# Mixer rows formed in place, block masks of layer 0 on another engine, and LoRA folded into the half-empty chunk of an NF4 feed-forward

**Profiler page.** One profiled execution on the slowest core, in us unless ns is written; L12 is line 12 of the kernel. 1 busy time (PEld: TensorE's weight loads), 2 busy tenths in 40 slices (PEclk: granted clock), 3 DMA queues, 4 the chain that ended last, 5 costly groups with the idle time before them and its releaser, 6 DMA issues.

```text
span 536.3 us, 4518 instructions; the slowest of 8 cores (530.8 to 536.3 us)
## 1 busy us (share of the span) xinstructions
PE 425.7 (79%) x1500; PEld 230.2 (43%) x1500; DVE 331.8 (62%) x447; ACT 301.0 (56%) x366; POOL 200.2 (37%) x127
## 2 busy tenths in 40 slices
PE   0034933039986999974999999999899999999996
PEld 0022422024533445432545555555445555555553
DVE  4689320072578877772689999998999954430000
ACT  0894460014654464443599989897999953421000
POOL 0155100069546759232035545454444522231000
PEclk9999977559999999995999999999999999999999
DMA  5999999670000002254999999889799962000000
GB/s 139 332 306 262 254 240 240 126 194 2 0 1 1 0 0 57 58 136 95 252 264 234 249 252 254 217 201 223 185 237 218 225 154 58 16 1 16 16 17 16
DMA packets 28200, 77.05 MB, mean 144 GB/s; under 512 B 4336, under 2 KB 9840, under 8 KB 28096
## 3 DMA queue, kind: packets, MB, share of 16 engines
q1 hardware_dynamic: 24416, 73.09, 52.7%
q0 software_dynamic: 2608, 3.15, 4.4%
q10 hardware_dynamic: 1152, 0.52, 0.3%
HBM read 77.16 MB, written 2.73 MB: 149 GB/s over the span
## 4 chain that ended last, share of the span: by engine, by line
PE 48%; DMA 2%; SPq 1%; issue 1%; ACT 0%
PE nf_acc L1279 23%; PE nf_acc L1262 21%; PE nf_acc L1297 3%; DMA nf_x<-in_dlb 2%; PE nf_acc L1284 1%; PE nf_acc L1266 1%; SPq L262 0%; SPq L271 0%; PE nf_acc L1288 0%; ACT nf_o L1209 0%; ACT nf_x L1202 0%; ACT nf_lb L1185 0%
## 5 line engine op out<-in xcount | busy, mean ns | idle before, releaser
L305 DVE SCALAR_TENSOR_TENSOR nf_work<-nf_codes,nf_work 128x1024 f32<-128x1024 int32 (+1 forms) x126 | 141.3, 1172 | 32.2 <-ACT nf_work L291 32.0
L291 ACT ACTIVATE nf_work<-nf_work,offs 128x1024 f32<-128x1024 f32 (+1 forms) x126 | 126.4, 1062 | 4.2 <-DVE nf_work L305 3.4
L1262 PE MATMUL nf_acc<-w_gu,w_attn 128*128 128x410 f32 x256 | 90.9, 507 | 0.9 <-ACT nf_x L1202 0.9
L316 POOL TENSOR_TENSOR w_attn<-w_attn,un_pool 128x1024 f32<-128x1024 f32 (+1 forms) x20 | 46.1, 2303 | 78.0 <-DVE w_attn L305 78.0
L1262 PEld LDWEIGHTS nf_acc<-w_gu,w_attn 128*128 128x128 f32 x256 | 48.2, 189 | 40.1 <-issue 39.8
L1279 PE MATMUL nf_acc<-nf_x,un_pool 128*128 128x410 f32 x176 | 62.1, 507 | 0.0
L1279 PE MATMUL nf_acc<-nf_x,w_attn 128*128 128x410 f32 x176 | 62.1, 507 | 0.0
L1055 PE MATMUL ly_pO<-w_attn,ly_xnt 128*128 128x512 f32 x128 | 57.8, 610 | 1.5 <-ACT ly_xnt L882 1.5
L291 ACT ACTIVATE nf_work<-nf_codes,offs 128x1024 f32<-128x1024 int32 (+1 forms) x42 | 45.8, 1091 | 5.6 <-DMA nf_codes<-in_codes 5.2
L1209 ACT ACTIVATE nf_o<-nf_acc,bd 128x410 f32<-128x410 f32 x8 | 4.8, 602 | 77.8 <-PE nf_acc L1288 77.8
L749 DVE BATCH_NORM_STATS2 ly_st<-hs 128x6 f32<-128x512 f32 x32 | 20.5, 682 | 41.3 <-DMA hs<-h 39.8
(11 more groups left out here) (182 smaller groups left out, 578.3 us busy)
## 6 DMA issues: line engine op xcount, KB each, us to landing
nf_codes<-in_codes SPq DMA_DIRECT2D x34, 512.0 KB, 12.0
un_pool<-in_absmax SPq DMA_DIRECT2D x50, 256.0 KB, 6.8
w_attn<-in_aw SPq DMA_DIRECT2D x16, 512.0 KB, 20.1
nf_absmax<-in_absmax SPq DMA_DIRECT2D x26, 256.0 KB, 7.0
w_attn<-in_am SPq DMA_DIRECT2D x8, 512.0 KB, 26.2
nf_codes<-in_codes SPq DMA_DIRECT2D x8, 384.0 KB, 6.7
w_gu<-in_am SPq DMA_DIRECT2D x4, 512.0 KB, 19.7
un_pool<-in_codes SPq DMA_DIRECT2D x4, 512.0 KB, 7.5
```

Source lines behind the costliest of these rows:

```text
L291: nc.scalar.activation(work[:, 0:n], (codes if i == 0 else work)[:, 0:n], ACT.Prelu, scale=scale, bias=offs[:, i:i + 1], alpha=leak).then_ ...
L305: nc.vector.scalar_tensor_tensor(out=(slots[u % len(slots)] if last else work)[:, 0:n], in0=codes[:, 0:n], scalar=offset, in1=work[:, 0:n] ...
L316: nc.gpsimd.tensor_tensor(top, top, absmax[:, 0:n], ALU.mult).then_inc(unpacked, 1)
L1262: mm(y, w[:, k * P:(k + 1) * P], xt[:, k], start=(k == 0), stop=False)
```

**Starting point.**

| what | us |
|---|---|
| median of 3 runs | 539.17 (538.41 to 544.56) |
| profiled execution, its own time | 538.13 |
| its span (slowest core) | 536.3 |
| PE busy | 425.7 (79%) |
| DVE busy | 331.8 (62%) |
| ACT busy | 301.0 (56%) |
| POOL busy | 200.2 (37%) |
| the eight cores' spans | 530.8 to 536.3 |

**Computes.**

```python
h = L0_tok(log_dt, Lambda, x, 1024)        # K[c,h,l] = Re sum_n Wc[c,h,n] * exp(dt_Lambda[h,n] * l): c 16, h 128, n 64, l 1024
h = concatenate([h, txt], axis=1)
h = h + layernorm(h) @ (W0 * blocks_on(mask0)).T            # 1024 x 1024, mask by 32 x 32 blocks
h = h + int8_style_ffn(layernorm(h))                        # SwiGLU, inner 512
h = h + layernorm(h) @ (W1 * blocks_on(mask1)).T + bias
h = h + L1_ffn(layernorm(h))

def L1_ffn(x1):                                             # D 1024, H 2752 = 21.5 * 128, R 16
    w_up = (NF4[codes] * repeat(absmax, 64)).reshape(H, D).T
    x2 = relu(x1 @ w_up + b_up + x1 @ lora_a @ lora_b)
    return x2 @ w_down + b_down + x2 @ down_lora_a @ down_lora_b
```

**Change tried.**

- The mixer's left factors are written into `m1` with 32 columns for each (channel, block), the 16 batch columns in the left or right half, the other half zero (a GpSimd memset at the start). Two products accumulate into 32 rows of PSUM, so that rows come out as `hs` wants them. ScalarE copies them to `hs`; `h0` and its transfers are gone.
- Layer 0's masks are applied on VectorE (`mask_first`), from PSUM, instead of on GpSimd. Layer 1's masks are summed later and stay on GpSimd.
- `PLACE` is a new list.
- Codes of units 4 to 7 are loaded into the space of layer 0's weights before `layers` ends.
- The last chunk, half empty, is computed first; the up-LoRA's `z` takes its other 64 columns. The down-LoRA's product runs in four groups of 32 columns, is folded by one more product, and stands in the last chunk's empty rows, opposite the rows of `dlb` that GpSimd copies there. The residual goes in as transposes instead of products with a scaled identity.

```diff
     def take_rows(half):
         nc.scalar.wait_ge(k_done, half + 1)
-        nc.scalar.activation(ev[:, channels(half)], ps[half], ACT.Copy).then_inc(k_taken, 1)
+        nc.scalar.activation(hs[:, TXT_TILES + half], ps[half], ACT.Copy).then_inc(k_taken, 1)
...
     def product(half):
-        for h in range(HCH)[channels(half)]:
-            last = nc.tensor.matmul(ps[half][:, h % (HCH // 2)], m1[:, h].rearrange("p a c -> p (a c)"), e2[:, h], start=True, stop=True)
+        nc.tensor.wait_ge(m1_ready, half + 1)
+        for a in range(NA):
+            for r in range(2):
+                for g in range(HCH // 4):
+                    h = HCH // 2 * half + 2 * g + r
+                    last = nc.tensor.matmul(ps[half][2 * B * g:2 * B * (g + 1), a * NB:(a + 1) * NB], m1[:, h, a], e2[:, h], start=(r == 0), stop=(r == 1))
...
                     elif n == 0:
-                        dve.wait_ge(mix["h_loaded"][t - TXT_TILES], 16)
+                        dve.wait_ge(mix["k_taken"], t - TXT_TILES + 1)
...
+    def mask_first(k):
+        nc.vector.wait_ge(blocks, k + 1)
+        nc.vector.wait_ge(w_loaded[k], 16)
+        wv = chunk(k).rearrange("p (g i) -> p g i", i=BW)
+        nc.vector.scalar_tensor_tensor(out=wv, in0=bank(k).unsqueeze(2).to_broadcast([P, NG, BW]), scalar=0.0, in1=wv,
+                                       op0=ALU.is_gt, op1=ALU.mult).then_inc(masked[0], 1)
...
-            mix["store"](lambda: sp.wait_ge(prep["summed"], TOK_ROWS // P))
+            sp.wait_ge(mix["k_taken"], TOK_ROWS // P)
             sp.wait_ge(prep["spread"], 2 * KC)
             for u in range(AHEAD):
                 unpack["load"](u)
             load_lora()
+            sp.wait_ge(proj_done[0], TILES)
+            unpack["load_ready"]()
...
-            def lora_z():
-                for k in range(KC):
-                    last = mm(z_acc, la[:, k], xt[:, k], start=(k == 0), stop=(k == KC - 1))
+            def up_product(u):
...
                 for k in range(KC):
+                    mm(y[0:LAST], w[:, k * P:k * P + LAST], xt[:, k], start=(k == 0), stop=False)
+                    last = mm(y[LAST:P], la[:, k], xt[:, k], start=(k == 0), stop=(k == KC - 1))
                 last.then_inc(z_done, 1)
...
+            def quarters():
+                pe.wait_ge(relu_ready, HJ)
+                for j in range(HJ):
+                    g, rows = 2 * RANK * (j % 4), slice(0, P if j < HJ - 1 else LAST)
+                    last = mm(acc[1][g:g + 2 * RANK, 0:TOK], la2[rows, j], x2[rows, j], start=(j < 4), stop=(j >= HJ - 4))
+                last.then_inc(quarters_done, 1)
+
+            def fold_quarters():
+                pe.wait_ge(quarters_taken, 1)
+                mm(acc[1][LAST:P, 0:TOK], fold[:], zs[:], start=True, stop=True).then_inc(z2_done, 1)
...
                         for t in range(TILES):
                             c = COUNT[t]
-                            mm(y[:, FIRST[t]:FIRST[t] + c], hs[:, t, n * P:(n + 1) * P], eye[:, 0:c], start=False, stop=False)
-                mm(y, lb2[:, n * P:(n + 1) * P], z2[:], start=False, stop=True).then_inc(down_done, 1)
+                            mm(y[:, FIRST[t]:FIRST[t] + c], hs[0:c, t, n * P:(n + 1) * P], ident32[0:c, 0:c], is_transpose=True, start=False, stop=False)
...
-            for j in range(HJ):
-                last = mm(z2_acc, la2[:, j], x2[:, j], start=(j == 0), stop=(j == HJ - 1))
-            last.then_inc(z2_done, 1)
```

More of the change, by code:

```diff
@@ L33 @@
 AHEAD = 4
+READY = 4
 HALF = 512
@@ L127 @@
 PLACE = {
[L128 to L136, removed]
@@ new lines @@
+    "mixer": (54, 94, 141, 182, 221, 258, 315, 464),
+    "sum_mask": (94, 126, 229, 245, 282, 363, 376, 389, 618, 644, 657, 670, 721, 737, 754, 767),
+    "spread_sum": (107, 139, 242, 258, 360, 415, 419, 422, 694, 697, 701, 717, 734, 750, 804, 807),
+    "sum_blocks": (112, 144, 246, 263, 364, 428, 433, 476, 828),
+    "mask_first": (128, 168, 302, 342, 375, 438, 452, 543),
+    "position_turns": (143,),
+    "block_sines": (205,),
+    "position_sines": (262,),
+    "position_exps": (295,),
@@ new lines @@
+    "moments0": (354, 418, 598, 805),
+    "inverse_root0": (376, 440, 619, 826),
+    "block_factors": (388,),
+    "right_factors": (394,),
+    "normalise0": (402, 450, 631, 856),
+    "load_ffn": (403,),
+    "turn_rows0": (416, 517, 656, 904),
+    "copy_rows0": (429, 529, 683, 916),
+    "projection0": (441, 481, 584, 620, 670, 756, 792, 832, 868, 928, 964, 1052, 1088),
+    "mixer_half": (544, 716),
+    "take_tables": (545,),
+    "take_rows": (586, 793),
+    "add_projection0": (656, 717, 904, 1124),
@@ new lines @@
+    "moments1": (670, 730, 968, 1137),
+    "inverse_root1": (691, 763, 996, 1158),
+    "normalise_ffn": (704, 780, 1008, 1170),
+    "smooth": (718, 862, 1029, 1184),
+    "amax_and_scales": (764, 918, 1074, 1229),
+    "to_integers": (811, 955, 1112, 1266),
+    "switch": (834,),
+    "mask_off": (840, 906, 929, 952, 974, 1006, 1074, 1112),
+    "turn_quantised": (915, 1040, 1178, 1313),
+    "copy_turned": (954, 1056, 1195, 1326),
+    "gate_and_up": (999, 1138, 1210, 1342),
+    "scale_gate_up": (1040, 1180, 1281, 1388),
@@ new lines @@
+    "silu": (1057, 1198, 1312, 1413),
+    "gate_times_up": (1096, 1228, 1320, 1444),
+    "clip": (1113, 1266, 1341, 1462),
+    "smooth_inter": (1134, 1277, 1366, 1491),
+    "amax_inter": (1158, 1296, 1408, 1526),
+    "to_integers_inter": (1182, 1319, 1424, 1552),
+    "turn_inter": (1251, 1382, 1444, 1596),
+    "copy_turned_inter": (1276, 1404, 1450, 1620),
+    "down_product": (1282, 1410, 1456, 1638),
+    "scale_down": (1311, 1433, 1512, 1677),
+    "add_ffn": (1336, 1460, 1527, 1691),
@@ new lines @@
+    "moments2": (1368, 1492, 1560, 1729),
+    "inverse_root2": (1389, 1514, 1588, 1755),
+    "normalise2": (1400, 1524, 1599, 1766),
+    "add_bias": (1414, 1558, 1613, 1781),
+    "turn_rows2": (1432, 1550, 1660, 1824),
+    "copy_rows2": (1444, 1567, 1672, 1849),
+    "projection2": (1478, 1514, 1561, 1602, 1672, 1717, 1752, 1788, 1835, 1882, 1918, 1964, 2000),
+    "bend0": (1500, 1540, 1807, 1894),
+    "limit0": (1540, 1580, 1823, 1924),
+    "bend1": (1578, 1612, 1860, 1945),
+    "limit1": (1600, 1625, 1905, 1964),
@@ L194 @@
+    "bend2": (1624, 1645, 1926, 1994),
+    "add_projection2": (1644, 1790, 1872, 2036),
+    "limit2": (1657, 1690, 1944, 2007),
+    "bend3": (1684, 1711, 1964, 2027),
+    "limit3": (1710, 1770, 1983, 2070),
+    "times_absmax": (1730, 1812, 2004, 2090),
+    "moments3": (1750, 1803, 1884, 2050),
+    "inverse_root3": (1771, 1836, 1906, 2071),
+    "normalise3": (1836, 1906, 1981, 2082),
+    "turn_rows3": (1870, 1953, 2036, 2096),
+    "copy_rows3": (1883, 1976, 2048, 2108),
 }
@@ L238, in unpacker, with turn_in @@
     limited = [sem(f"limited{i}") for i in range(STAGES)]
[L239 to L245, removed]
+    unpacked, scaled, used, ready_loaded = (sem(n) for n in "unpacked scaled used codes_ready".split())
+    def turn_in(u, rings, first, sizes):
+        stage, n = (0, u) if u < AHEAD else (1, u - first)
+        size = sizes[stage]
+        return stage, rings[stage][n % size], n % size, n // size + 1, u - size if n >= size else None
     def codes_of(u):
-        return turn_in(u, (ahead_in[0], beside_in[0]))
+        if AHEAD <= u < AHEAD + READY:
+            return slots[u].bitcast(I32), ready_loaded, READY, None
+        stage, codes, i, loads, before = turn_in(u, (ahead_in[0], beside_in[0]), AHEAD + READY, (2, 7))
+        return codes, loaded[stage][0][i], loads, before
     def absmax_of(u):
-        return turn_in(u, (ahead_in[1], beside_in[1]))
+        stage, absmax, i, loads, before = turn_in(u, (ahead_in[1], beside_in[1]), AHEAD, (1, 5))
+        return absmax, loaded[stage][1][i], loads, before
     def work_of(u):
-        return turn_in(u, (ahead_work, beside_work))
+        return turn_in(u, (ahead_work, beside_work), AHEAD, (2, 3))[1::3]
     def load_codes(u):
         n = unit_columns(u)
-        stage, codes, i, _, before = codes_of(u)
+        codes, arrived, _, before = codes_of(u)
         if before is not None:
             nc.sync.wait_ge(limited[-1], before + 1)
-        nc.sync.dma_start(codes[:, 0:n], io["codes"][u * P:(u + 1) * P, 0:n]).then_inc(loaded[stage][0][i], 16)
+        nc.sync.dma_start(codes[:, 0:n], io["codes"][u * P:(u + 1) * P, 0:n]).then_inc(arrived, 16)
     def load_absmax(u):
         n = unit_columns(u)
-        stage, absmax, i, _, before = absmax_of(u)
+        absmax, arrived, _, before = absmax_of(u)
         if before is not None:
@@ L271, in load_absmax, with load_ready @@
             nc.sync.dma_start(absmax[NFB * g:NFB * (g + 1), 0:n],
-                              io["absmax"][2 * u + g:2 * u + g + 1, 0:n].to_broadcast([NFB, n])).then_inc(loaded[stage][1][i], 16)
+                              io["absmax"][2 * u + g:2 * u + g + 1, 0:n].to_broadcast([NFB, n])).then_inc(arrived, 16)
+    def load_ready():
+        for u in range(AHEAD, AHEAD + READY):
```

(121 more changed lines are left out.)

252 lines of the change are left out of this document (92 added, 160 removed).

**Predicted.** The prediction took the token rows' way through DRAM to hold the first part and TensorE to bound from about 252 us on, VectorE close behind. Sum: 539 - 27 - 23 = 489 us, range 476 to 504.

**Outcome.** Run time went down by 6.2%.

The changed kernel took 505.66 us (median of 4 runs, 505.25 to 508.97) against 538.79 us for the kernel before in the same runs: ratio 0.938, 95% interval 0.930 to 0.945, so 33 us faster. 50 us were forecast; the time lies above the stated range.

What follows compares the result with a forecast made beforehand.

Steps and rivals of the forecast that it cites:

- the second part: From about 252 us on, where TensorE is the bound: 23 us less work forecast on that engine.
- The first part gains 27 us: Stretch where token rows travel through DRAM: rows formed in place remove most of VectorE's 39.8 us wait, gain 27 us.
- Four column groups run beside one another: Down-LoRA product on TensorE: 15.4 us should shrink to about 4 plus a fold of under 1.
- The up-LoRA vanishes beside the half chunk: Up-LoRA on TensorE: its 7.5 us should vanish beside the half chunk, some 6 us net.
- No new wait over 2 us in the second part: Unpacking had kept up, some units ahead; codes in advance help at the start, so no new wait over 2 us.
- Nothing else changes on TensorE: Unstated assumption about TensorE's other work in the second part; the sum has no term for it.
- The residual by transposes saves 5 us, the rank products 1: TensorE, second part: one-pass transposes save about half of 8.4 us and its narrow remainder, 5; dropped rank products give 1.
- The way to the other side: Engines wait across tiles, VectorE can't feed TensorE: only some 8 us left, 531 us; within 2% had chance 0.03.

**Why the prediction had the way right and the size wrong.**

The main cause of the 33 us is that the token rows no longer travel through DRAM. 50 us had been forecast, 27 from this and 23 from less work on TensorE in the second part. Before, VectorE waited 39.8 us for them and TensorE 29.6 us in one piece behind it; after, the second part of the kernel begins at 219.7 us instead of 250.9. With a way through DRAM alone put back the kernel took 522.7 us (ratio to the kernel before 0.975 instead of 0.938), so that 20 of the 33 us were lost, and the second part began at 236.3 us. So 16.7 of the 31.3 us gained ahead of the second part are what a way through DRAM costs in the new order of tasks. The other 14.6 weren't separated between the slower form that the old way had, the new order of tasks and the masks on VectorE.

Point by point:

- *The first part gains 27 us, since most of the 39.8 us goes.* Right in the way, and 31.3 us in size, which is the balance of two larger numbers. The first token tile is turned 46.0 us sooner (68.7 instead of 114.6 us), and 14.7 of that are lost again until the second part. The narrow projection and the second half of the mixer's products, 3.7 and 4.0 us, were done in the idle time before and now follow that turn. GpSimd has a new wait of 15.5 us for layer 1's weights ahead of a smoothing that others need; with the task that waits moved behind the smoothing the second part began 4.8 us sooner, but the whole kernel gained only 2.5 us, within its noise, so this share stays open.
- *Four column groups run beside one another, so the down-LoRA shrinks from 15.4 us to about 5.* Right: 16.8 us of path became 5.9. With all products in one group they took 15.47 us instead of 5.12, and the kernel 9.5 us more. The narrow projection's row in the profile of before (128 instructions of 380 ns, 7.3 us busy) had shown it: count times mean is 6.7 times busy there, against 1.4 times for the full-width products (256 of 507 ns, 90.9 us busy). The Trainium skill, "TensorEngine Tiling (Array Packing)", Key Properties, says that different tiles can load weights and multiply in parallel, and its table under Theoretical Speedup gives up to 4x where the small dimension is 32 or less. The trace agrees that they run in parallel, with 3.0x.
- *The up-LoRA vanishes beside the half chunk, 6 us net.* Right: half chunk and `z` together took 7.2 us, as `z` alone had (7.4), so that one chunk of 5.7 us is saved.
- *No new wait over 2 us in the second part; codes in advance help at its start.* This step failed. TensorE stood still for 5.7 and 3.4 us, and the next chunk, at a lower granted clock (0.74), took 7.69 us instead of 5.7. ScalarE's fixed order had the copy of `z` behind the first step of three units, and the first relu behind more of them. The first of the three waited 8.2 us for codes issued in advance. All four units' codes count into one semaphore, so that it waited for the last of them: issued at 212.3 us, 7 us before the second part, with six more loads right behind, landed at 228.3, 8.6 us into it, while half of the four took 10.5 us or less. That lateness was the slowest core's: on the others the two gaps were up to 2.6 and 3.4 to 3.8 us, by the order alone or nearly so. With the copy ahead of the units and the first two relus earlier, and the loads issued as before, one gap of 0.57 us was left and the kernel was 7.3 us faster. The diff showed the order (step 2 for `z`, step 3 for the first relu); the prediction counted the work taken off TensorE and didn't ask what had been put ahead of it on another engine.
- *Nothing else changes on TensorE.* This was assumed without a word, and it is the second failed step: the sum has no term for it. Each of 20 chunks became 0.30 us longer, 6 us in all: the rank product went from rows 0 to 79 to rows 64 to 127, and the load of its weights no longer started 0.34 us ahead but 0.01 us ahead, near the end of the running product. On all 128 rows, half of them zeros, chunks took 5.69 us again and the kernel was 5.1 us faster. The Trainium skill, "TensorEngine Tiling (Array Packing)", Key Properties, states: "Changing tiling mode (not just tile) drains the TensorE"; under Tiling Modes, Available Configurations, it lists 64 x 128 as a mode of its own. The traces agree with that, at 0.3 us for a switch there and back, and none with 80 or 128 rows. That the drain is the reason is not shown by itself.
- *The residual by transposes saves 5 us, the rank products 1.* The first term was too large: a round down went from 16.24 to 15.81 us, 3.4 us over eight rounds, 2.0 from the residual and 1.4 from the rank products. Busy time had been taken for path: on the path the residual took 0.89 us a round, and 0.65 after. A wait of 1.2 us for the first output copy took part of it back.
- *The way to the other side: VectorE, 95% busy, can't feed a faster TensorE.* It didn't come: from 300 to 400 us TensorE was busy for 100.0 us, with VectorE at 90.95.

Of 23 us forecast for the second part 1.5 came. With both failed steps mended at once, order and rows, the kernel took 490.7 us beside a kernel before of 536.9; on the scale of 538.8 that is 493. It is near the 489 of the sum in part by luck, since the first part gave 4 us more than its term and the residual 3 us less.

**What to carry to other kernels.**

When a change shortens the bounding engine's work, read the new order of the engines that feed its first products: a small copy behind a task that waits for a transfer, or behind several long ones, stops everything. Loads in advance help only if they land before they are waited for, and loads that share a semaphore are all as late as the last of them. A small product that uses half the rows of the array among full ones can cost more than one on all rows padded with zeros; and count times mean against busy, compared with the same ratio of full-width products, shows in the profile before which products already run beside one another.

**What the runs showed of the hardware that was not expected.**

- A weight load for rows 64 to 127 alone, between loads for all rows, started 0.01 us ahead of its product instead of 0.34, and the switch there and back cost 0.3 us. With 80 or 128 rows the load started 0.34 us ahead, under the running product.
- 44 instructions of 410 columns on 32 columns of weights: 15.47 us in one column group, 5.12 us in four taken in turn.
- Loads issued together land apart, and not alike on all cores. Four loads of 512 KB issued within 2.5 us, with six of 256 KB behind them, took on the slowest core 9.4 us (the quickest), 10.5 (the median) and 15.9 (the last) from issue to landing, at 240 GB/s from 210 to 228 us; on the other cores the last took 10.4 to 13.1 us.
